# Expert weights by DMA and ScalarE, one key product for two tiles, and a new order around the last tile

**Profile.** One profiled execution on the slowest core, in us unless ns is written; L12 is line 12 of the kernel. 1 busy time (PEld: TensorE's weight loads), 2 busy tenths in 40 slices (PEclk: granted clock), 3 DMA queues, 4 the chain that ended last, 5 costly groups with the idle time before them and its releaser, 6 DMA issues.

```text
span 329.1 us, 10636 instructions
## 1 busy us (share of the span) xinstructions
PE 296.5 (90%) x3934; PEld 246.8 (75%) x3934; DVE 247.8 (75%) x686; ACT 201.4 (61%) x432; POOL 109.9 (33%) x179
## 2 busy tenths in 40 slices
PE   6799899999999999999999999999998888878590
PEld 5767787798779868986888698869786778666480
DVE  0566387969796978787778878887888876777785
ACT  3356566557575757565656566657666648798550
POOL 4013223332433243415251516160524240154243
PEclk9599999999999999999999999999999999999787
DMA  7440056000100010001000100000000000000011
GB/s 198 127 123 16 2 154 180 18 2 18 35 17 0 16 32 16 0 16 32 16 2 17 29 16 16 19 13 16 16 16 0 2 2 3 1 10 24 20 33 48
DMA packets 18198, 10.86 MB, mean 33 GB/s; under 512 B 4544, under 2 KB 17984, under 8 KB 18176
## 3 DMA queue, kind: packets, MB, share of 16 engines
q1 hardware_dynamic: 17632, 10.09, 11.1%
q10 hardware_dynamic: 416, 0.29, 0.4%
q0 software_dynamic: 128, 0.20, 0.3%
HBM read 9.51 MB, written 1.06 MB: 32 GB/s over the span
## 4 chain that ended last, share of the span: by engine, by line
PE 71%; DVE 9%; issue 6%; POOL 5%; ACT 3%; DMA 2%; POOLq 2%; SPq 0%; DVEq 0%; ACTq 0%
PE TR L1206 9%; PE SC L1032 8%; PE AV L1178 8%; PE AV L989 7%; PE AV L991 5%; PE AV L990 5%; PE G L1058 4%; PE G L997 4%; PE TR L1237 3%; PE TR L997 2%; DMA w<-in_WqT 2%; DVE s L675 2%; POOL x L577 2%; PE G L989 2%; POOLq L571 2%
## 5 line engine op out<-in xcount | busy, mean ns | idle before, releaser
L559 POOL TENSOR_TENSOR rs<-ve,half 128x1 f32<-128x1 f32 x16 | 8.8, 549 | 115.5 <-DVE ve L832 115.5
L538 POOL TENSOR_TENSOR p<-s,rc 128x512 f32<-128x512 f32 x32 | 33.4, 1043 | 40.2 <-DVE rc L664 40.1
L299 ACT ACTIVATE Y<-AV 128x512 f32<-128x512 f32 x48 | 28.6, 597 | 26.7 <-PE AV L991 25.4
L1206 PE MATMUL TR<-wo,at 128*64 128x128 f32 x512 | 31.5, 276 | 2.0 <-ACT at L392 2.0
L316 ACT ACTIVATE s<-s 128x512 f32<-128x512 f32 x32 | 19.8, 628 | 22.0 <-DVE s L687 22.0
L1032 PE MATMUL SC<-Y,xts 128*64 128x256 f32 x256 | 31.4, 386 | 0.7 <-ACT Y L299 0.7
L1206 PEld LDWEIGHTS TR<-wo,at 128*64 128x64 f32 x512 | 27.6, 137 | 4.8 <-ACT at L392 3.8
L1178 PEld LDWEIGHTS AV<-pt,V 64*64 64x64 f32 x1024 | 28.3, 134 | 3.8 <-issue 2.7
L1178 PE MATMUL AV<-pt,V 64*64 64x64 f32 x1024 | 30.5, 221 | 0.0
L989 PE MATMUL AV<-xhi,mhi 128*128 128x256 f32 x96 | 30.2, 315 | 0.0
L303 ACT ACTIVATE V<-AV 128x512 f32<-128x512 f32 x32 | 19.0, 596 | 15.9 <-PE AV L991 15.4
(11 more groups left out here) (171 smaller groups left out, 763.6 us busy)
## 6 DMA issues: line engine op xcount, KB each, us to landing
ctxt<-in_ctxT SPq DMA_DIRECT2D x8, 128.0 KB, 2.3
xk<-in_x SPq DMA_DIRECT2D x8, 128.0 KB, 2.1
w<-in_W SPq DMA_DIRECT2D x1, 1024.0 KB, 5.8
wsel<-in_W2T SPq DMA_DIRECT2D x1, 1024.0 KB, 5.9
out_x<-x SPq DMA_DIRECT2D x16, 64.0 KB, 1.5
xt_in<-in_xTr SPq DMA_DIRECT2D x7, 128.0 KB, 2.4
xts<-in_xT SPq DMA_DIRECT2D x7, 128.0 KB, 2.2
w<-in_WkT SPq DMA_DIRECT2D x2, 256.0 KB, 3.8
```

The costliest lines, as they stand in the source:

```text
L299: A(Y[:, :, u, :], y_bank(u).rearrange("p (a t) -> p a t", a=2), ACT.Copy).then_inc(s["y_sb"], 1)
L538: pl.tensor_tensor(p1[:, js, :, :].rearrange("p j b k -> p (j b) k"), s1[:, js, :, :].rearrange("p j b k -> p (j b) k"), rc1[:, js, :].rea ...
L1206: last = mm(TR[b * S:(b + 1) * S, 0, 0:D], at[:, j, b, :], wo[:, j, :], start=(j == 0), stop=(j == J - 1))
```

**Starting point.**

| | before |
|---|---|
| median of three runs | 333.16 us (330.83 to 333.67) |
| profiled execution | 331.59 us, span 329.1 us |
| TensorE matmul busy | 296.5 us (90%) |
| VectorE busy | 247.8 us (75%) |
| ScalarE busy | 201.4 us (61%) |
| GpSimd busy | 109.9 us (33%) |
| granted TensorE clock, mean | 0.974 |

**Task.**

```python
# x: (32, 64, 128)
x = layernorm(x + softmax(q @ k.T + position_bias) @ v @ Wo)          # 16 heads of 64
x = layernorm(x + local_attention(x @ xWq.T + bq, ctx @ xWk.T + bk, ctx @ xWv.T + bv) @ xWo.T + bo)
last = x[:, -1, :]
sel = argmax(softmax(gelu(last @ Wp1 + bp1) @ Wp2 + bp2))             # one of 8 experts a sequence
h = gelu(x @ W1[sel] + b1[sel])                                       # 128 -> 256
x = layernorm(x + 0.3 * ((h @ W2[sel] + b2[sel]) @ fWo + fbo))
```

**Modification.**

- The key product of both tiles of a pair is one matmul of 256 columns in the even tile's `kv`, with one copy (`ktb`, now 256 wide).
- In the main loop `x2_transpose` stands behind the next tile's scores instead of ahead of them, in both steps of a pair.
- The second sequence's expert weights come by DMA from `w12` to `wsel` (tiles 0 to 13; VectorE copies those of tiles 14 and 15); the first sequence's by VectorE for tiles 0 to 3 and by ScalarE from tile 4 on.
- The router's first group is finished one step sooner on VectorE, `route_hidden(1)` and the load of the Gelu table come later in the last step, and `w2wo(2)`, `w2wo(3)` use the bank `SC` instead of `G`.
- Behind the last step, the order of `up`, `down`, `gelus`, `choose` and the router's second and third group is changed.

```diff
@@ SyncE
+            def choose1(t):
+                need(sp, s["f_ps"], t - WS + 1)
+                if t == NT - 3:
+                    sp.wait_ge(s["sel_ok"], 2)
+                e = sp.value_load(sel[0:1, 2 * t + 1:2 * t + 2], min_val=0, max_val=(E - 1) * WEXP)
+                sp.dma_start(wsel[:, t % WS, 1, :], w12[:, bass.ds(e, WSEL)]).then_inc(wsel1_ld[t % WS], 16)
...
+            sp.wait_ge(s["sel_ok"], 1)
+            sp.wait_ge(s["w2_sb"], 4)
+            for t in range(WS + 1):
+                choose1(t)
+            for t in range(NT):
+                if t + WS + 1 < NT - 2:
+                    choose1(t + WS + 1)
+                store(t)
@@ ScalarE
-            def kt_out(t):
-                act.wait_ge(s["kt_ps"], t + 1)
-                need(act, s["kbd_ok"], 2 * t)
-                A(ktb[:, :], G[:, 0, 0:P], ACT.Identity, bias=xbk[:, 0:1]).then_inc(s["kt_sb"], 1)
+            def kt_out(q):
+                act.wait_ge(s["kt_ps"], q + 1)
+                need(act, s["kbd_ok"], 4 * q)
+                A(ktb[:, :], G[:, 0, 0:PT], ACT.Identity, bias=xbk[:, 0:1]).then_inc(s["kt_sb"], 1)
@@ choose
-                e = act.value_load(sel[0:1, 2 * t + 1:2 * t + 2], min_val=0, max_val=(E - 1) * WEXP)
-                A(wsel[:, t % WS, 1, :], w12[:, bass.ds(e, WSEL)], ACT.Copy).then_inc(s["wsel1_ok"], 1)
+                e = act.value_load(sel[0:1, 2 * t:2 * t + 1], min_val=0, max_val=(E - 1) * WEXP)
+                A(wsel[:, t % WS, 0, :], w12[:, bass.ds(e, WSEL)], ACT.Copy).then_inc(s["wsel0_ok"], 1)
@@ step
-                if final:
-                    nc.scalar.preload_act_table(ACT.Gelu)
                 for b in range(2):
                     act.wait_ge(s["av_ps"], 2 * t + b + 1)
...
                 if final:
+                    nc.scalar.preload_act_table(ACT.Gelu)
                     act.wait_ge(s["sel_ok"], 1)
-                    choose(0)
-                    choose(1)
-                    choose(2)
                     route_gelu(1, SC[:, 1, :])
                     gelus(0)
@@ behind the steps
             gelus(2)
+            act.wait_ge(s["wsel0_ok"], 4)
             choose(4)
             gelus(3)
             choose(5)
+            choose(6)
+            gelus(4)
             x2t_out(NT - 2, G[:, 1, :])
...
             choose(11)
+            choose(12)
             route_exp(2)
             nc.scalar.preload_act_table(ACT.Gelu)
-            for t in range(10, NT):
+            gelus(10)
+            choose(13)
+            gelus(11)
+            choose(14)
+            gelus(12)
+            choose(15)
+            for t in range(13, NT):
                 gelus(t)
-                if t + 2 < NT:
-                    choose(t + 2)
@@ VectorE, choose
-                need(dve, s["f_ps"], t - WS + 1)
-                v.tensor_copy(wsel[:, t % WS, 0, :], w12[:, bass.ds(e, WSEL)]).then_inc(s["wsel0_ok"], 1)
+                if t < 4:
+                    v.tensor_copy(wsel[:, t % WS, 0, :], w12[:, bass.ds(e, WSEL)]).then_inc(s["wsel0_ok"], 1)
@@ step
                 if final:
-                    route_probs(0)
-                    route_index(0)
-                    dve.wait_ge(s["sel_ok"], 1)
...
-                    choose(0, expert(0))
-                    choose(1, expert(1))
-                    choose(2, expert(2))
+                    for u in range(4):
+                        choose(u, first[u])
...
+                if nxt and not fill:
+                    route_probs(0)
+                    route_index(0)
@@ behind the steps
-            tile(3, 9, expert(9))
+            e = tile(3, 9, e)
             norm2(NT - 1)
-            tile(4, 10, expert(10))
-            tile(5, 11, expert(11))
             route_probs(1)
             route_index(1)
+            e = tile(4, 10, e)
+            e = tile(5, 11, e)
             route_logits(2, G[:, 0, :])
-            tile(6, 12, expert(12))
+            e = tile_add(6, 12, e)
             route_probs(2)
             route_index(2)
+            dve.wait_ge(s["sel_ok"], 3)
+            copy1(NT - 2)
+            copy1(NT - 1)
+            tile_norm(6)
@@ TensorE, kv
-                mm(G[:, 0, 0:P], xwk[:, :], ctxt[:, c * P:(c + 1) * P], start=True, stop=True).then_inc(s["kt_ps"], 1)
+                if c == 0:
+                    mm(G[:, 0, 0:PT], xwk[:, :], ctxt[:, :], start=True, stop=True).then_inc(s["kt_ps"], 1)
@@ up
-                            pe.wait_ge((s["wsel0_ok"], s["wsel1_ok"])[b], t + 1)
+                        if f == 0 and b == 0:
+                            pe.wait_ge(s["wsel0_ok"], t + 1)
+                        elif f == 0 and t < NT - 2:
+                            pe.wait_ge(wsel1_ld[t % WS], 16 * (t // WS + 1))
+                        elif f == 0:
+                            pe.wait_ge(s["wsel1_ok"], t - NT + 3)
@@ step
                 transposes(TR, lambda j: p1[:, j, :, :].rearrange("p b k -> p (b k)"), p1_ready, s["pt1_ps"])
+                if not fill:
+                    x2_block()
                 if nxt and prev:
...
                     scores1(t + 1, 1 - c)
+                if fill and (not isinstance(t, int) or t >= 2):
+                    x2_block()
...
                 if final:
-                    pe.wait_ge(s["kt_sb"], t + 1)
+                    pe.wait_ge(s["s2_in"], 2 * t)
                     w2wo(2)
-                    pe.wait_ge(s["vbd_ok"], 2 * (t + 1))
                     w2wo(3)
@@ behind the steps
             up(5)
+            up(6)
             transposes(G, s2_block, free2_last, s["pt2_ps"])
             down(2)
             down(3)
             pv2(NT - 1, 1)
-            up(6)
+            up(7)
             out_transpose(NT - 1)
-            up(7)
+            down(4)
             out_product(NT - 1)
-            down(4)
             up(8)
```

More of the change, by code:

```diff
@@ L158, in build @@
         qs = sb("qs", [P, P])
-        ktb = sb("ktb", [P, P])
+        ktb = sb("ktb", [P, PT])
         kbd = sb("kbd", [P, 2, RG, S])
@@ L203, in build @@
         s = {n: sem(n) for n in names}
+        wsel1_ld = [sem("wsel1_ld%d" % i) for i in range(WS)]
         block = ctx.enter_context(nc.Block())
@@ L219, in load_ctx @@
             def load_ctx(q):
-                need(sp, s["kt_ps"], 2 * q)
                 need(sp, s["vx_ps"], 2 * q)
@@ L275, in _, with store @@
                 load_xk(q)
-            with sp.Fori(0, NT) as t:
-                sp.wait_ge(s["out_ok"], t + 1)
-                sp.dma_start(out_dram[bass.ds(t * P, P), :], x2[:, bass.ds(t * D, D)]).then_inc(s["out_st"], 16)
+            def choose1(t):
[4 more added lines that the diff above has]
+                sp.dma_start(wsel[:, t % WS, 1, :], w12[:, bass.ds(e, WSEL)]).then_inc(wsel1_ld[t % WS], 16)
+            def store(t):
+                sp.wait_ge(s["out_ok"], t + 1)
+                sp.dma_start(out_dram[t * P:(t + 1) * P, :], x2[:, t * D:(t + 1) * D]).then_inc(s["out_st"], 16)
+            sp.wait_ge(s["sel_ok"], 1)
[6 more added lines that the diff above has]
+                store(t)
             sp.wait_ge(s["out_st"], 16 * NT)
@@ L334, in w2_out @@
                 A(w12v[:, 2 * n:2 * n + 2, O_W2:O_B1].rearrange("p e (c n) -> p e c n", c=FC),
-                  (AV, G)[n // 2][:, n % 2, :].rearrange("p (e c n) -> p e c n", e=2, c=FC), ACT.Copy
+                  (AV, SC)[n // 2][:, n % 2, :].rearrange("p (e c n) -> p e c n", e=2, c=FC), ACT.Copy
                   ).then_inc(s["w2_sb"], 1)
@@ L424, in step @@
                     gelus(1)
-                    choose(3)
                 if prev:
@@ L431, in step @@
                     y_out(q + 1, 7)
-                if nxt:
-                    kt_out(t + 1)
+                if nxt and odd:
+                    kt_out(q + 1)
             act.wait_ge(s["rel_ps"], 1)
@@ L481, in _ @@
             pt2_out(NT - 1)
-            gelus(4)
-            choose(6)
             gelus(5)
             choose(7)
-            ot_out(NT - 1)
             gelus(6)
             choose(8)
+            ot_out(NT - 1)
             gelus(7)
@@ L522, in _, with key_block @@
             pool.wait_ge(s["c_small"], 176)
-            def key_block(t):
-                pool.wait_ge(s["kt_sb"], t + 1)
+            def key_block(t, c, q):
+                pool.wait_ge(s["kt_sb"], q + 1)
                 need(pool, s["s2_ps"], 2 * t)
@@ L529, in key_block @@
                     pl.tensor_tensor(kbd[:, b, :, :],
-                                     ktb[:, b * S:(b + 1) * S].unsqueeze(1).broadcast_to([P, RG, S]),
+                                     ktb[:, c * P + b * S:c * P + (b + 1) * S].unsqueeze(1).broadcast_to([P, RG, S]),
                                      headmask[:, :].unsqueeze(2).broadcast_to([P, RG, S]), ALU.mult
@@ L550, in keep2, with step @@
                 pl.tensor_tensor(x2[:, bass.ds(t * D, D)], x2s[:, :], x2s[:, :], ALU.add).then_inc(s["x2_keep"], 1)
-            def step(t, c, prev=True, nxt=True, q=None):
-                if q is not None and c == 0:
```

(82 more changed lines are left out.)

**Effect.** New time over old: 0.9876, so faster.

The changed kernel takes 327.92 us (median of four runs, 327.61 to 329.16), the kernel before 332.87 us beside it. The ratio is 0.9876 with a 95% interval of 0.9845 to 0.9907: 4.1 us faster by the ratio, 5.0 us by the medians. The profiled execution took 327.61 us, with a span of 325.8 us against 329.1 us.

The account below looks back on a forecast made before the run. TensorE was taken to bound the main loop, and waits rather than a full engine the end; gains of 1 + 1.2 + 1 + 3.8 = 7 us gave 326 us, 8 times in 10 between 321 and 331.5.

Parts of the forecast that it names:

- the main loop's term: Main loop, bounded by TensorE: moved transposes and the single key product together gain about 1 us.
- the last part: Router's third group behind the last step: 3 us back, and 0.8 us from lighter tiles on VectorE, 3.8 us.
- Nearly all its waiting is the transpose, and behind the scores this wait goes: Main loop, even step: TensorE's 3.8 us wait over six pairs for the older tile's second-stage transpose goes.
- the 0.5 us in the odd step that the prediction subtracted: Main loop, odd step: TensorE waits 0.5 us for ScalarE's copy before the attention product, giving back about 3 us.
- The danger that the prediction named: Main loop: ScalarE's later transposed-tile copy delays exponentials and attention copies 0.7 us in 14 steps, 10 us; total 337 us.
- The single key product saves 0.5 us: Main loop: one key product per pair saves TensorE little, since the columns stay; counted as 0.5 us.
- The table load: about 1.2 us: Last step: the 1.28 us load ahead of ScalarE's attention copies makes TensorE wait 1.03 us; about 1.2 us go.
- 1 us around the last tile, from the copies that leave VectorE: Last tile: copies `up` needs leave VectorE's in-order stream; partly hidden behind GpSimd, so 1 us gained.
- 3 us back from the third group, and 0.8 us more: Router's third group: ScalarE's 2.66 us and TensorE's 3.02 us waits yield 3 us; lighter VectorE tiles 0.8 us.
- The transfers: Expert weights by DMA: a 263 KB transfer lands in some 4 us; nine issued ahead, so not late.

**Why the prediction was right, and where its terms were wrong.**

The forecast was 326 us, faster, 7 us in all: 1 us from the main loop, 1.2 us from the place of the table load, 1 us around the last tile, 3.8 us behind the router's third group. Measured were 327.92 us, 4.1 us less by the ratio (0.9876, 0.9845 to 0.9907). The direction and the place were right; the main loop's term had the wrong sign, and the last part was much too large. Of the gain, some 0.6 us at GpSimd and 0.7 us outside the span were in none of its terms: the first is luck, the second was not foreseen and its cause is open.

**The main cause: the end, where VectorE's in-order stream is lighter and better ordered, so the last tile's second stage and the router's third group come sooner.** From the last value product of the main loop at 249 us, the traces need 79.96 us before and 76.64 us after. The transpose of the last tile's second stage comes 2.3 us sooner behind this mark (49.78 us behind it in the changed kernel, 52.07 us in the kernel before), the third Exp 3.2 us (55.05 against 58.28 us), the end 3.3 us. The gain needs the parts together: the changed kernel with the weight copies put back on VectorE and ScalarE took 330.56 us, with the table load put back 330.6 us, and the kernel before with only the new copies and the table's new place 330.49 us, all with a third of the gain or less (ratios 0.9961, 0.9961 and 0.9972 against 0.9876). Alone the new copies gave 0.9942 and the table's place nothing (1.0005).

Not shown is how the 3.3 us divide among the parts. Some 0.6 us of them hang on a chance outcome on GpSimd, told at the end; the prediction didn't have it. The granted clock has a share that no run separates: it was 0.50 from 309 to 315 us in the kernel before and 1.00 up to TensorE's last work in the changed one. The kernel with the new order and the old copies had its third Exp no sooner than before (58.25 us), but with half the clock from 292 to 296 us, which neither main trace has. With the new copies and the table behind but the old order, at the full clock up to 309 us, the Exp came at 57.55 us, only 0.7 us sooner. How the copies alone bring 1.9 us isn't shown by their trace, which is of an execution 1.6 us above the median. Another 0.7 us of the 4.0 us between the two profiled executions lie outside the span, and their cause is open.

**"Nearly all its waiting is the transpose, and behind the scores this wait goes": half right.** The 3.8 us went, and the 0.5 us in the odd step that the prediction subtracted came, 0.51 us six times over (3.1 us). But it overlooked that the scores, now first, have a wait of their own: VectorE must have read their bank, 0.21 us in each even step, 1.1 us in all. 4.2 us of waiting replace 3.8 us. With the transposes put back ahead of the scores the six pairs took 192.25 us, moved 192.88 us; most of the difference falls into the first pair (32.43 us moved, 31.95 us put back, between the same marks), for a reason that isn't known. The loop loses 0.7 us where 1 us of gain had been summed. The danger that the prediction named, ScalarE's later copy pushing its exponentials back by 0.7 us in every step, did not come: from the second pair on a pair takes 32.09 us, against 32.04 us before.

**"The single key product saves 0.5 us": no.** With it, and the transposes at their old place, a pair takes 32.06 us; before it was 32.05 us. The columns are the same, and TensorE spends its time on them.

**"The table load: about 1.2 us": the right size, with a condition that was missed.** Put back ahead of the attention copies, it makes TensorE wait 1.43 us longer and the last tiles follow 1.45 us later; the whole takes 330.6 instead of 327.92 us, and of the 2.4 us that its trace is longer at the end, 0.9 us are GpSimd's chance outcome. But moved alone in the kernel before it is worth nothing (ratio 1.0005), because VectorE, busy with weight copies until 277.15 us, can't take the product sooner. The 1.03 us wait of TensorE that was read for it was real, and had a second wait right behind it. From before to after, the end result of tile 14's second stage comes 0.7 us sooner.

**"1 us around the last tile, from the copies that leave VectorE": about right.** The transpose of the last tile's second stage comes 2.3 us sooner. Less the 0.7 us of tile 14 and the some 0.6 us of chance, 1.0 us are left for the copies; this is an estimate from the traces.

**"3 us back from the third group, and 0.8 us more": the waits were read rightly, but their worth was much too large.** This is the term that was most mis-sized: 3.8 us were counted, and the traces show 1.0 us. The wait of 3.02 us before tile 12 shrank to 0.27 us and the third Exp came 3.2 us sooner, but 2.3 us of that it had from the last tile, and tile 13 now waits 1.52 us for ScalarE's copy. The change also hangs the rest of the third group and two new copies of 0.43 us on VectorE between the addition of tile 6 and its norm: tile 6 is 3.85 us sooner, tile 7 only 2.36 us, so 1.5 us go back there. Only behind tile 7 is 0.9 us gained again, where the kernel before has three more copies on VectorE and half the clock on TensorE.

**The transfers** were no risk: they land in 2.3 us where 4 us had been estimated.

**What to carry to other kernels.**

A wait that ends last may have another one right behind it: before a wait is priced, look at what the engine that takes the result next is doing at the earlier moment; here a 1.1 us gain on TensorE met a VectorE with no idle time, until its queue was cleared as well. When an instruction is moved out of a wait, whatever stands first in its stead brings its own waits, and the buffer that the moved one shares with its new neighbour can stall in the other half of a loop. Parts of a change can need each other: here, taking out any one of three lost two thirds of the gain or more, and one of them alone gave nothing, so such parts are tried together and taken out one by one. And before two traces are set against each other, the granted clock of the same stretch belongs beside them; a trace with half the clock on the path doesn't show what an order of instructions is worth.

**What the runs showed of the hardware that was not expected.**

GpSimd and VectorE got in each other's way at the same pair of instructions, with two outcomes. VectorE's two subtractions of tile 15 and GpSimd's first addition for tile 0, in the changed kernel:

```profile
287.09 1.50 DVE L705 TENSOR_TENSOR s<-s,mx 128x512 f32<-128x512 f32 x2
...
287.58 0.46 POOL L595 TENSOR_TENSOR x<-x,w 64x128 f32<-64x128 f32 x1 [1.11 <-issue]
288.89 0.41 POOL L595 TENSOR_TENSOR x<-x,w 64x128 f32<-64x128 f32 x1 [0.85 <-POOL x L595]
```

and with the transposes put back, where this part of the program is the same:

```profile
286.27 1.28 DVE L705 TENSOR_TENSOR s<-s,mx 128x512 f32<-128x512 f32 x2
```

```profile
286.76 1.06 POOL L595 TENSOR_TENSOR x<-x,w 64x128 f32<-64x128 f32 x1 [1.11 <-issue]
288.96 0.41 POOL L595 TENSOR_TENSOR x<-x,w 64x128 f32<-64x128 f32 x1 [1.13 <-issue]
```

The addition starts 0.49 us behind the subtractions both times. Once it takes 0.46 us and they take 1.50 us; once it takes 1.06 us and they 1.28 us, and GpSimd's next addition starts 2.20 instead of 1.31 us behind it, 0.9 us that the tiles behind it inherit (the addition of tile 7 is at 61.28 against 60.41 us behind the mark). The changed kernel with the weight copies put back went the first way too (0.46 and 1.50 us); the kernel before and the other four went the second (1.06 to 1.07 us). In the kernel before the next addition starts 1.92 us behind the first, so some 0.6 us of the 3.3 us between the two traces of before and after is this. How often an execution goes either way isn't known. The Trainium skill, SBUF — State Buffer, section "SBUF: two separate sides", says that VectorE with two SBUF inputs and a GpSimd instruction that reads SBUF lock each other out of a shared port for a whole instruction, whoever is first; one of the two being longer by 0.2 or 0.6 us agrees with that.

The load of ScalarE's table took 1.28 us in its row and, put back ahead of the attention copies, cost 1.43 us on the path. The Trainium skill, ScalarE: Activation LUTs, section "What ACT_TABLE_LOAD costs", gives about 1283 ns for the load, which agrees, and a drain of about 1380 ns beside it; here the measurement differs: a cost on the path of 1.43 us leaves no room for it, and in the kernel before ScalarE starts its next copy at 274.58 us, right behind the load that began at 273.29 us.

The time of the kernel before goes with TensorE's mean granted clock from execution to execution. Of 41 further executions, the nine with 0.963, the lowest, took 332.88 to 334.23 us and the three with 0.979, the highest, 329.98 to 330.62 us. That the clock is the cause isn't shown by this; the traces only show what a stretch at 0.50 costs one layer (2.08 instead of 1.16 us).
